# Graph attention: a second copy of the step's weights in PSUM, read from there by VectorE

**Profiler page.** One profiled execution on the slowest core, in us unless ns is written; L12 is line 12 of the kernel. 1 busy time (PEld: TensorE's weight loads), 2 busy tenths in 40 slices (PEclk: granted clock), 3 DMA queues, 4 the chain that ended last, 5 costly groups with the idle time before them and its releaser, 6 DMA issues. The chain is left out here.

```text
span 4467.0 us, 53624 instructions
## 1 busy us (share of the span) xinstructions
PE 3174.0 (71%) x13256; PEld 2330.8 (52%) x13257; DVE 1824.5 (41%) x3478; ACT 868.0 (19%) x1462; POOL 2072.3 (46%) x2020
## 2 busy tenths in 40 slices
PE   6165757677767776469991478888889998627992
PEld 4044545454545555436661366677777785424551
DVE  4254545455545556501115533333434445431114
ACT  5000000000000002222220122222222223522330
POOL 0655546565554441722220466666666660252231
PEclk9577778788788887579995689999999999758996
DMA  4334334343333332332223544444444440142225
GB/s 139 117 106 115 113 99 128 103 118 103 107 102 90 92 91 69 123 130 79 82 77 124 156 131 130 134 129 128 130 128 127 130 117 5 35 151 82 84 85 191
DMA packets 313360, 489.08 MB, mean 109 GB/s; under 512 B 55130, under 2 KB 213147, under 8 KB 312987
## 3 DMA queue, kind: packets, MB, share of 16 engines
q0 software_dynamic: 95232, 263.59, 19.9%
q1 hardware_dynamic: 199592, 194.23, 14.0%
q10 hardware_dynamic: 18388, 29.78, 2.0%
HBM read 404.97 MB, written 82.42 MB: 109 GB/s over the span
## 5 line engine op out<-in xcount | busy, mean ns | idle before, releaser
L808 POOL DMA_INDIRECT room<-h_table,src_idx x784 | 840.6, 1072 | 681.8 <-PE at_pss L986 434.0
L1975 POOL DMA_INDIRECT em_msg<-xn_table,src_idx x784 | 800.5, 1021 | 516.2 <-issue 216.3
L1031 PE MATMUL at_ps<-room,at_member 128*128 128x264 f32 x2336 | 726.6, 468 | 109.1 <-DVE at_member L822 68.4
L1031 PEld LDWEIGHTS at_ps<-room,at_member 128*128 128x128 f32 x2336 | 516.8, 231 | 258.7 <-DVE at_member L822 83.5
L2056 PE MATMUL em_psa<-em_msg,em_member 128*128 128x256 f32 x2336 | 554.4, 393 | 67.2 <-issue 35.6
L2056 PEld LDWEIGHTS em_psa<-em_msg,em_member 128*128 128x128 f32 x2336 | 458.5, 197 | 149.0 <-issue 67.4
L2049 PE MATMUL em_pse<-em_We,em_attr_t 128*128 128x256 f32 x1552 | 396.3, 409 | 71.0 <-DVE em_msg L2000 39.0
L2049 PEld LDWEIGHTS em_pse<-em_We,em_attr_t 128*128 128x128 f32 x1552 | 311.5, 206 | 132.9 <-DVE em_msg L2000 45.7
L2102 ACT ACTIVATE em_msg<-em_msg 128x1024 f32<-128x1024 f32 x196 | 207.3, 1057 | 663.2 <-DVE em_msg L2000 449.5
L2000 DVE TENSOR_TENSOR em_msg<-em_pse,em_msg 128x1024 f32<-128x1024 f32 x196 | 235.0, 1220 | 190.4 <-remote 133.1
L2006 DVE TENSOR_TENSOR acc<-em_psa,acc x146 | 61.7, 422 | 505.5 <-remote 298.3
(11 more groups left out here) (368 smaller groups left out, 3762.8 us busy)
## 6 DMA issues: line engine op xcount, KB each, us to landing
at_dst_row<-dst_flat SPq DMA_DIRECT2D x98, 512.0 KB
em_attr<-in_edge_attr_dram SPq DMA_DIRECT2D x97, 512.0 KB
room<-x_sorted SPq DMA_DIRECT2D x57, 516.0 KB, 3.5
room<-h_table,src_idx POOLq DMA_INDIRECT x784
at_resets<-reset_flat SPq DMA_DIRECT2D x784, 8.0 KB
m0c_rows<-y_table ACTq DMA_DIRECT2D x7, 1792.0 KB, 8.2
em_msg<-xn_table,src_idx POOLq DMA_INDIRECT x784
m1c_rows<-y_table ACTq DMA_DIRECT2D x7, 1792.0 KB, 11.6
```

The source lines that it names most:

```text
L808: pool.indirect_dma_start(msg[:, s, j, :], None, mem.h_table[:, :], bass.IndirectOffsetOnAxis(ap=mem.src_idx[:, c:c + 1].bitcast(u32), axi ...
L1031: ins = nc.tensor.matmul(ps_a[:, which, 0:MSG], member[which][:, j, :], msg[:, s, c, :], start=(j == 0), stop=False)
L1975: pool.indirect_dma_start(msg[:, s, j, :], None, mem.xn_table[:, :], bass.IndirectOffsetOnAxis(ap=mem.src_idx[:, c:c + 1].bitcast(u32), ax ...
```

**Timings so far.**

| what | value |
|---|---|
| time, median of three runs | 4465.64 us (4452.95 to 4518.77) |
| the profiled execution: its own time, its span | 4468.73 us, 4467.0 us |
| granted TensorE clock, share of full speed | 0.826 |
| busy over the whole span: PE, DVE, ACT, POOL | 71%, 41%, 19%, 46% |
| first and last gather of the attention stage (L808) start | 135.9 us, 1649.8 us |
| one gather of that stage, shortest, median, longest | 940, 946, 2011 ns |
| 400 to 500 us: busy PE, DVE, ACT, POOL, of 100 us | 67.82, 53.57, 4.97, 60.72 us |
| 1000 to 1200 us: busy PE, DVE, ACT, POOL, of 200 us | 145.71, 105.38, 11.36, 116.79 us |
| the exponential of the weights (L1106), 37 of them | 16.1 us, 435 ns each |

**Reference program.**

```python
h = jnp.einsum('nf,fhd->nhd', x, W)
a_src = jnp.sum(h * att_src, axis=-1)
a_dst = jnp.sum(h * att_dst, axis=-1)
e = jax.nn.leaky_relu(a_src[src] + a_dst[dst], NEG_SLOPE)
e_max = jax.ops.segment_max(e, dst, num_segments=N)
e_exp = jnp.exp(e - e_max[dst])
denom = jax.ops.segment_sum(e_exp, dst, num_segments=N)
alpha = e_exp / (denom[dst] + 1e-16)
out = jax.ops.segment_sum(h[src] * alpha[:, :, None], dst, num_segments=N)
```

**Modification.** ScalarE takes the exponential twice: first into a PSUM bank, in the order chunk, head, and then into the score column of the rows as before. The multiplication on VectorE takes its weights from the PSUM copy; TensorE waits for the copy in the rows before the first product of a step. The spread scale moves from its own bank into unused columns of the bank of the carries, and its old bank becomes that of the weights.

```diff
--- before.py
+++ after.py
@@ -729,11 +729,11 @@
         ps_s = ctx.enter_context(nc.psum_tensor("at_pss", [P, 2, 512], fp32))
         ps_t = ctx.enter_context(nc.psum_tensor("at_pst", [P, 512], fp32))
         ps_c = ctx.enter_context(nc.psum_tensor("at_psc", [P, 512], fp32))
-        ps_r = ctx.enter_context(nc.psum_tensor("at_psr", [P, 512], fp32))
+        ps_w = ctx.enter_context(nc.psum_tensor("at_psw", [P, 512], fp32))
         made, marked, spread, taken = sem("made"), sem("marked"), sem("spread"), sem("taken")
         scored, turned, scanned, crossed = sem("scored"), sem("turned"), sem("scanned"), sem("crossed")
         chained, carried, carry_in, turned_back = sem("chained"), sem("carried"), sem("carry_in"), sem("turned_back")
-        shifted, weighted, msg_done = sem("shifted"), sem("weighted"), sem("msg_done")
+        shifted, weighted, kept, msg_done = sem("shifted"), sem("weighted"), sem("kept"), sem("msg_done")
         scale_in, scale_ready, scale_spread, rescaled = sem("scale_in"), sem("scale_ready"), sem("scale_spread"), sem("rescaled")
         first_ready, first_read, first_summed, first_out = \
             sem("first_ready"), sem("first_read"), sem("first_summed"), sem("first_out")
@@ -748,6 +748,8 @@
         turn_back = ps_t[:, P:2 * P]
         cross = [ps_c[0:1, w * VW:w * VW + P] for w in range(2)]
         edge_of = [ps_c[0:1, w * VW + P:(w + 1) * VW] for w in range(2)]
+        scale_of_rows = ps_c[:, 2 * VW:2 * VW + HEADS]
+        weight = ps_w[:, 0:SC * HEADS]
         block = ctx.enter_context(nc.Block())
 
         def heads_first(tile, h0):
@@ -912,8 +914,9 @@
             def weigh(k, s, quarter):
                 dve.wait_ge(weighted, k + 1)
                 part = msg[:, s, quarter * HC:(quarter + 1) * HC, :].rearrange("p c (h w) -> p (c h) w", w=HW)
+                of = weight[:, quarter * HC * HEADS:(quarter + 1) * HC * HEADS]
                 nc.vector.tensor_tensor(part[:, :, 0:HD], part[:, :, 0:HD],
-                                        part[:, :, HD:HW].to_broadcast([P, HC * HEADS, HD]), ALU.mult).then_inc(msg_done, 1)
+                                        of.unsqueeze(2).to_broadcast([P, HC * HEADS, HD]), ALU.mult).then_inc(msg_done, 1)
 
             def rescale(k, pairs):
                 first, _, _, further = pairs
@@ -921,7 +924,7 @@
                 dve.wait_ge(first_out, 2 * k + 2)
                 dve.wait_ge(more_out, further + 1)
                 of_tile = tile_at(acc, first).rearrange("p (h w) -> p h w", w=HW)
-                nc.vector.scalar_tensor_tensor(of_tile, ps_r[:, 0:HEADS].unsqueeze(2).to_broadcast([P, HEADS, HW]), 1.0, of_tile,
+                nc.vector.scalar_tensor_tensor(of_tile, scale_of_rows.unsqueeze(2).to_broadcast([P, HEADS, HW]), 1.0, of_tile,
                                                op0=ALU.add, op1=ALU.mult).then_inc(rescaled, 1)
 
             def mark_further(k, p, pairs):
@@ -1023,7 +1026,7 @@
             def spread_scale(k):
                 pe.wait_ge(scale_ready, k + 1)
                 pe.wait_ge(first_ready, 2 * k + 1)
-                nc.tensor.matmul(ps_r[:, 0:HEADS], member[0][0:1, 0, :], scale_1[:, :], start=True, stop=True).then_inc(scale_spread, 1)
+                nc.tensor.matmul(scale_of_rows, member[0][0:1, 0, :], scale_1[:, :], start=True, stop=True).then_inc(scale_spread, 1)
 
             def products(which, k, s, p, half):
                 for j in range(half * HC, (half + 1) * HC):
@@ -1035,6 +1038,7 @@
                 if half == 0:
                     pe.wait_ge(first_ready, 2 * k + p + 1)
                     pe.wait_ge(first_out, 2 * k + p + 1)
+                    pe.wait_ge(kept, k + 1)
                 pe.wait_ge(msg_done, 4 * k + 2 * p + half + 1)
                 ins = products(p, k, s, p, half)
                 if half == 1:
@@ -1103,7 +1107,8 @@
 
             def weights(k, s):
                 act.wait_ge(shifted, 2 * k + 2)
-                nc.scalar.activation(weight_col(s), shift[:, :, :], ACT.Exp).then_inc(weighted, 1)
+                nc.scalar.activation(weight.rearrange("p (c h) -> p h c", h=HEADS), shift[:, :, :], ACT.Exp).then_inc(weighted, 1)
+                nc.scalar.activation(weight_col(s), shift[:, :, :], ACT.Exp).then_inc(kept, 1)
 
             def copy_first(k, p, t):
                 act.wait_ge(first_summed, 2 * k + p + 1)
```

**Predicted.** The prediction took the chain that TensorE and VectorE hand back and forth to bind the attention stage, not the gathers. Sum: 4465.6 - 12 + 2, about 4456 us, between 4425 and 4478.

**Outcome.** The kernel now needs 2.0% more time.

The changed kernel is slower. Its median is 4559.94 us of 10 runs (4528.71 to 4581.88), against 4472.59 us of 10 runs of the kernel before (4438.31 to 4522.66). The ratio is 1.0205, with a 95% interval of 1.0162 to 1.0247. The profiled execution took 4571.99 us, its span is 4570.2 us, and the granted TensorE clock is 0.821 (0.826 before).

A forecast was written before the change was run, and what follows sets the result against it.

The forecast's parts named there:

- VectorE's multiplication keeps its time: Attention stage: the multiplication, reading its second operand from PSUM, should stay at 1213 ns, so 196 of them gain nothing.
- The gathers lose 50 to 65 us of stretch: GpSimd's 784 gathers: about 99 us is stretch beside other work; half to two thirds, 50 to 65 us, goes.
- Most of that turns into longer waits for a slot, and 8 to 15 us are gained: GpSimd mostly waits longer for ring slots; of VectorE's 33 us wait ahead of the scores, 8 to 15 us is gained.
- GpSimd's 434 us of waiting for slots: Attention stage: 33 waits for a slot TensorE has yet to free, 434 us, taken to show the gathers do not bind.
- The second exponential costs 0 to 5 us: ScalarE: one more exponential per step, 49 x 0.44 = 22 us, mostly in idle time; delaying a partial sum's copy costs 0 to 5 us.
- The scale's new place: The scale in the carries' bank: read and written at other moments than the carries; no cost was given.
- The strongest way to the other side: ScalarE's second exponential holds the second partial sum's copy, and TensorE, every step; no gather gain: 4465.6 + 22, about 4488 us.

**Why the prediction was wrong.**

The forecast was a small gain, 4456 us within 4425 to 4478 us; the kernel became 2% slower, 4559.94 against 4472.59 us (ratio 1.0205, 1.0162 to 1.0247).

**The main cause.** The multiplication with both operands in SBUF had held GpSimd's gathers back; with its weights read from PSUM it no longer does, the gathers come closer together (1.31 instead of 1.39 us from start to start on average within their bursts), and TensorE's products count as done later while they run. From the start of a group of eight products to the rise of its semaphore it took 6.01 us while gathers ran before the change, and 8.29 us after it, against 2.24 and 2.42 us in the same two kernels where none ran; this time holds the backlog ahead of the group. VectorE, which waits for these semaphores, works later, and the attention stage took 94.7 us longer. Three measurements show it. With the extra copy of the weights in SBUF instead of PSUM, and all else of the change in place, the time was that of the kernel before (ratio 0.9998, 0.9951 to 1.0045) and the mean gather went from 1003 back to 1069 ns. With gathers for the first four steps only, the two kernels took 4141.73 and 4141.90 us. With the changed kernel's gathers set 1.50 instead of 1.25 us apart, by a tile that GpSimd clears after each gather, it took 0.9569 of the kernel before's time (0.9528 to 0.9610).

**VectorE's multiplication keeps its time: right.** 1213 ns were forecast to stay and 1208 ns were measured.

**The gathers lose 50 to 65 us of stretch, the time by which they take longer beside other work: right.** They lost 54.1 us. A gather beside the multiplication took 1.96 us before and 0.94 us after. By the Trainium skill, "SBUF — State Buffer", section "Who interferes with whom", a VectorE instruction with two SBUF inputs contends with a GpSimd instruction that reads SBUF, and one with at most one such input, outside the 2-port performance modes, does not; the trace agrees, with these two numbers. Part of the stretch stayed: beside VectorE's marking of the membership matrix, which still reads two SBUF inputs, a gather took 1.51 us on average both before and after.

**Most of that turns into longer waits for a slot, and 8 to 15 us are gained: the step that failed.** GpSimd's waits for a free slot of the ring did grow, by 161.1 us, but because the slots came free later. VectorE's wait ahead of the scores fell by 33.3 - 27.9 = 5.4 us only. In its place came longer waits of VectorE for work that comes from TensorE: 89.1 us more ahead of the scan over the chunks' carries, 84.1 us more for the carry columns, less what other waits gave back; over the stage 94.7 us were lost where 8 to 15 us were to be gained. The forecast treated GpSimd's 434 us of waiting for slots as proof that the gathers were off the path. They were, as work to be waited for; but they act on the path through the time at which TensorE's products count as done, and that did not appear in the busy times, as the ends of matmuls in the profile are modelled. It could be seen before the change: the kernel before has waits that the profile puts down to "remote", 66.6 us of them ahead of the carries' scan, and a group of products there takes 6.01 us to its semaphore with gathers and 2.24 us without.

**The second exponential costs 0 to 5 us: right, as far as shown.** It was forecast at 0.44 us each, 22 us off the path; the one into PSUM takes 13.5 us for 48, and with all additions in place but the copy in SBUF nothing was lost that can be measured. The scale's new place was not tried alone; it was in that kernel too.

**The strongest way to the other side was another one.** It was ScalarE's second exponential holding back a partial sum, for 4488 us. That did not happen; the effect on TensorE was not among the ways considered.

**What stays open** is why TensorE's products count as done late while gathers follow closely. The runs show that spacing cures it, not which resource the two share, nor whether the products themselves or only their completion are late. By the Trainium skill, "SBUF — State Buffer", section "Who interferes with whom", "PE and ACT never wait on anyone" at the ports of SBUF; no run here shows whether the conflict lies there, and for the time the measurement decides, 8.29 us instead of 2.42 us for a group of products. The spacing may not be the whole of it: with 8 gathers started in the last 10 us, TensorE's semaphores rose 4.55 us after the modelled end before the change and 6.14 us after it. Whether the longer bursts make this difference, or VectorE's reads of PSUM during them, was not separated. That the added clearing of a tile helps by something other than the spacing was not tried either, nor the clearing in the kernel before.

**What to carry to other kernels.**

An operand moved from SBUF to PSUM took VectorE's multiplication out of GpSimd's way here (the mean gather fell from 1072 to 1003 ns), and that is a gain only if what GpSimd then does faster hurts nobody: ask what gathers that come closer together will collide with. Where matmul ends are modelled, compare the start of the waiting instruction with the matmul's end; waits put down to "remote" right behind TensorE, as the 189.2 us here, are a sign that its work is done later than drawn. Where gathers have slack, as here with 595.1 us of waiting for slots, spacing them out can be worth more than speeding them up: the changed kernel with its gathers 1.50 instead of 1.25 us apart took 4.3% less time than the kernel before.

**What was not expected of the hardware.**

- From start to semaphore, groups of eight float32 products take 2.42 us without gathers and 8.29 us with gathers 1.25 us apart, but 2.64 us with gathers 1.50 us apart and a tile cleared between them: a quarter of a microsecond, or the clearing, decides.
- Products that are late raise their semaphores up to 10.27 us after the modelled end in one step, while the starts of matmuls after them are drawn on time.
- GpSimd's 226.2 us of added clearing made the kernel faster, not slower.
